# Node stages in groups of four columns, one folded router layernorm, two maxima for the top two

### Which function is being tuned?

```python
x = x + gnn_0(_layernorm(x), ...)
x = x + ffn_0(_layernorm(x)[None], ...)[0]     # h = x @ W_gat; graph attention; top 2 of 4; two experts per node
x = x + gnn_1(_layernorm(x), ...)
x = x + ffn_1(_layernorm(x)[None], ...)[0]

def ffn_1(x, gamma, beta, Wr, br, W1, b1, W2, b2):
    xn = (x - mu) * rsqrt(var + EPS) * gamma + beta
    logits = xn @ Wr + br                      # 8 experts
    top_vals, top_idx = top_k(logits, 2)
    w = softmax(top_vals)
    y = sum over e of (gelu(xn @ W1[e] + b1[e]) @ W2[e] + b2[e]) * w_full[..., e, None]
```

### What does the change do?

`NodeNorm` makes the layernorm group by group (four columns, seven groups), with the mean and variance combined by a second DVE operation for each column; ACT takes the root, and PE transposes and multiplies one group while DVE makes the next. In the router the two layernorms become one by a scale and a bias on the variance, and gamma and beta are applied by ACT as it copies the transposed columns; the rows stored for the experts are without them, so the second expert loop applies them at its copy of each transposed tile, by two operations of 128 columns for the one of 256. `top2_gates` finds the two best by two maxima, `route` makes its running sums by a scan and takes the slots from the two picks, `invert` makes its one-hot arrays in two halves and PE starts after the first; the expert of each tile is found while PE inverts. `block_z` keeps the layernorm as it was.

```diff
+NODE_GROUPS = tuple((j, min(j + 4, J)) for j in range(0, J, 4))
...
+class NodeNorm:
...
+    def begin(self, v, link, x, g):
+        j0, j1 = NODE_GROUPS[g]
+        for j in range(j0, j1):
+            v.bn_stats(self.st[:, j, :], x[:, j, :]).then_inc(link.sem, 1)
+        link.loop_end(j1 - j0)
+        v.wait_ge(link.sem, link.n)
+        for j in range(j0, j1):
+            v.bn_aggr(self.mv[:, j, :], self.st[:, j, :]).then_inc(link.sem, 1)
+        link.loop_end(j1 - j0)
+        v.wait_ge(link.sem, link.n)
+        v.tensor_scalar(self.var[:, j0:j1], self.mv[:, j0:j1, 1], self.scale, self.bias, ALU.mult, ALU.add).then_inc(self.var_ready, 1)
...
+    def root(self, act, g):
+        j0, j1 = NODE_GROUPS[g]
+        act.wait_ge(self.var_ready, g + 1)
+        act.activation(self.std[:, j0:j1], self.var[:, j0:j1], ACT.Sqrt).then_inc(self.std_ready, 1)
+    def end(self, v, link, xl, x, g):
+        j0, j1 = NODE_GROUPS[g]
+        v.wait_ge(self.std_ready, g + 1)
+        link(v.reciprocal(self.rstd[:, j0:j1], self.std[:, j0:j1]))
+        for j in range(j0, j1):
+            v.tensor_scalar(xl[:, j, :], x[:, j, :], self.mv[:, j, 0:1], self.rstd[:, j:j + 1],
+                            ALU.subtract, ALU.mult).then_inc(self.xl_ready, 1)
+def turn_group(pe, c, ps, xl_ready, ps_free, turned, g):
...
+    j0, j1 = NODE_GROUPS[g]
+    pe.wait_ge(xl_ready, j1)
+    for k in range(K):
+        if g:
+            pe.wait_ge(ps_free, (g - 1) * K + k + 1)
+        for j in range(j0, j1):
+            ins = pe.transpose(ps[k][:, (j - j0) * P:(j - j0 + 1) * P], c.xl[:, j, k * 128:(k + 1) * 128], c.ident[0:P, 0:P])
+        ins.then_inc(turned, 1)
...
+def copy_group(act, c, ps, ps_free, turned, g, scaled=None):
...
+    for k in range(K):
+        act.wait_ge(turned, g * K + k + 1)
+        to, of = c.xt[:, k, j0 * P:j1 * P], ps[k][:, 0:(j1 - j0) * P]
+        if scaled is None:
+            ins = act.copy(to, of)
+        else:
+            ins = act.activation(to, of, ACT.Identity, bias=scaled[:, 1, k:k + 1], scale=scaled[:, 0, k:k + 1])
+        ins.then_inc(ps_free, 1)
 
...
-def top2_gates(v, link, s, gates, chosen, t, big, tri, exp_in, exp_out, n_exp):
+def top2_gates(v, link, c, s, m2, exp_ready, exp_done):
...
-    s_i = spread(s, 3, [P, J, e, e])
-    s_k = spread(s, 2, [P, J, e, e])
-    rank, top, rsum = t[:, :, :, 0], t[:, :, 0, 1], t[:, :, 0, 2]
-    link(v.tensor_tensor(big, s_k, s_i, ALU.is_equal))
-    link(v.tensor_tensor(big.rearrange("p j i k -> p j (i k)"), big.rearrange("p j i k -> p j (i k)"),
-                         spread(tri, 1, [P, J, e * e]), ALU.mult))
-    link(v.tensor_reduce(rank, big, AX_X, ALU.add))
-    link(v.tensor_tensor(big, s_k, s_i, ALU.is_gt))
-    link(v.tensor_reduce(t[:, :, :, 3], big, AX_X, ALU.add))
-    link(v.tensor_tensor(rank, rank, t[:, :, :, 3], ALU.add))
-    link(v.tensor_scalar(rank, rank, 2.0, None, ALU.is_lt))
-    link(v.tensor_copy(chosen.rearrange("p e j -> p j e"), rank))
-    link(v.tensor_reduce(top, s, AX_X, ALU.max))
-    v.tensor_tensor(exp_in, s, spread(top, 2, [P, J, e]), ALU.subtract).then_inc(n_exp[0], 1)
-    v.wait_ge(n_exp[1], n_exp[2])
-    link(v.tensor_tensor(exp_out, exp_out, rank, ALU.mult))
-    link(v.tensor_reduce(rsum, exp_out, AX_X, ALU.add))
-    link(v.reciprocal(rsum, rsum))
-    link(v.tensor_tensor(gates.rearrange("p e j -> p j e"), exp_out, spread(rsum, 2, [P, J, e]), ALU.mult))
+    top, key, best, below = m2.top, m2.key, m2.best, m2.below
+    picks = [c.pick[:, i, 0:e, :].rearrange("p e j -> p j e") for i in range(2)]
+    wide = lambda ap: spread(ap, 2, [P, J, e])
+    def pick(i, score, t):
+        link(v.tensor_reduce(t, score, AX_X, ALU.max))
+        if i:
+            v.tensor_tensor(m2.gap[:], t, top[:, 0, :], ALU.subtract).then_inc(exp_ready, 1)
+        link(v.tensor_tensor(key[:], score, wide(t), ALU.is_equal))
+        link(v.tensor_tensor(key[:], key[:], spread(m2.order[:], 1, [P, J, e]), ALU.mult))
+        link(v.tensor_reduce(best[:], key[:], AX_X, ALU.max))
+        link(v.tensor_tensor(picks[i], key[:], wide(best[:]), ALU.is_equal))
+    for i in range(e):
+        ins = v.memset(m2.order[:, i:i + 1], float(e - i))
+    link(ins)
+    pick(0, s, top[:, 0, :])
+    link(v.scalar_tensor_tensor(below[:], picks[0], -3e38, s, ALU.mult, ALU.add))
+    pick(1, below[:], top[:, 1, :])
+    link(v.tensor_tensor(c.chosen[:, 0:e, :], c.pick[:, 0, 0:e, :], c.pick[:, 1, 0:e, :], ALU.add))
+    v.wait_ge(exp_done, 1)
+    link(v.tensor_scalar(best[:], m2.ratio[:], 1.0, None, ALU.add))
+    link(v.reciprocal(c.gate[:, 0, :], best[:]))
+    link(v.tensor_tensor(c.gate[:, 1, :], c.gate[:, 0, :], m2.ratio[:], ALU.mult))
...
 def block_gat_tables(nc, c, io):
...
-                transpose_nodes(pe, c, ps_turn, xl_ready, turn_free, turned)
-                pe.wait_ge(turn_free, TURNS)
+                def product(g):
+                    pe.wait_ge(turn_free, (g + 1) * K)
+                    for j in range(*NODE_GROUPS[g]):
+                        for k in range(K):
+                            ins = pe.matmul(ps_h[:, j * HX:(j + 1) * HX], c.xt[:, k, j * P:(j + 1) * P], w_gat[:, k, :],
+                                            start=(k == 0), stop=(k == K - 1))
+                    return ins
+                turn_group(pe, c, ps_turn, norm.xl_ready, turn_free, turned, 0)
                 pe.wait_ge(w_in, 48)
-                for j in range(J):
-                    for k in range(K):
-                        ins = pe.matmul(ps_h[:, j * HX:(j + 1) * HX], c.xt[:, k, j * P:(j + 1) * P], w_gat[:, k, :],
-                                        start=(k == 0), stop=(k == K - 1))
-                ins.then_inc(h_summed, 1)
+                for g in range(1, len(NODE_GROUPS)):
+                    turn_group(pe, c, ps_turn, norm.xl_ready, turn_free, turned, g)
+                    product(g - 1)
+                product(len(NODE_GROUPS) - 1).then_inc(h_summed, 1)
 
...
-                layernorm_stats(v, link, c.x, st, small, std[:], var_ready, 1, std_ready)
-                layernorm_apply(v, link, c.xl, c.x, small, xl_ready)
                 link(v.memset(c.most_of[:], -3e38))
+                norm.begin(v, link, c.x, 0)
+                for g in range(len(NODE_GROUPS)):
+                    if g + 1 < len(NODE_GROUPS):
+                        norm.begin(v, link, c.x, g + 1)
+                    norm.end(v, link, c.xl, c.x, g)
...
-def route(v, link, m, c, experts, tiles, scratch, count_ready, counted, ps_cnt):
...
+def route(v, link, c, experts, scratch, count_ready, counted, ps_cnt):
...
-    link(v.tensor_copy(run_a[:], chosen))
-    a, b, step = run_a, run_b, 1
-    while step < J:
-        link(v.tensor_copy(b[:, :, 0:step], a[:, :, 0:step]))
-        link(v.tensor_tensor(b[:, :, step:J], a[:, :, step:J], a[:, :, 0:J - step], ALU.add))
-        a, b, step = b, a, 2 * step
-    link(v.tensor_tensor(a[:], a[:], chosen, ALU.subtract))
+    link(v.memset(reset[:], 1.0))
+    link(v.memset(reset[:, :, 0:1], 0.0))
+    link(v.tensor_tensor_scan(flat(run[:]), flat(reset[:]), flat(chosen), 0.0, ALU.mult, ALU.add))
+    link(v.tensor_tensor(run[:], run[:], chosen, ALU.subtract))
     v.wait_ge(counted, 1)
 
     link(v.tensor_scalar(size[:], ps_cnt[:, e:2 * e], 127.0 - 63.5, 1.0 / 128, ALU.add, ALU.mult))
     link(v.tensor_scalar(size[:], size[:], ROUND, -ROUND, ALU.add, ALU.add))
-    link(v.memset(start[:], 0.0))
-    for i in range(1, e):
-        link(v.tensor_tensor(start[:, i:i + 1], start[:, i - 1:i], size[:, i - 1:i], ALU.add))
+    link(v.tensor_tensor_scan(start[:], c.ones[:, 0:e], size[:], 0.0, ALU.mult, ALU.add))
+    link(v.tensor_tensor(start[:], start[:], size[:], ALU.subtract))
+    link(v.scalar_tensor_tensor(before[:], start[0:P, :], 128.0, ps_cnt[0:P, 0:e], ALU.mult, ALU.add))
+    link(v.tensor_tensor(run[:], run[:], spread(before[:], 2, [P, e, J]), ALU.add))
+    for i in range(2):
+        link(v.tensor_tensor(used[:], run[:], c.pick[:, i, 0:e, :], ALU.mult))
+        link(v.tensor_reduce(slot[:, i, :], used.rearrange("p e j -> p j e"), AX_X, ALU.add))
+def expert_of_tile(v, link, c, experts, tiles, start, later, passed, expert_of, known):
+    e = experts
     link(v.tensor_tensor(later[:], spread(start[0:1, 1:e], 1, [1, tiles, e - 1]),
                          spread(c.row[0:1, 0:tiles], 2, [1, tiles, e - 1]), ALU.is_le))
     link(v.tensor_reduce(passed[:], later[:], AX_X, ALU.add))
     link(v.tensor_copy(expert_of[:], passed[:]))
-    link(v.tensor_scalar(start[:], start[:], 128.0, None, ALU.mult))
-    link(v.tensor_tensor(before[:], start[0:P, :], ps_cnt[0:P, 0:e], ALU.add))
-    link(v.tensor_tensor(a[:], a[:], spread(before[:], 2, [P, e, J]), ALU.add))
-    link(v.tensor_tensor(a[:], a[:], chosen, ALU.mult))
-    link(v.tensor_reduce(slot[:, 1, :], a.rearrange("p e j -> p j e"), AX_X, ALU.max))
-    link(v.tensor_scalar(b[:], chosen, -1e6, 1e6, ALU.mult, ALU.add))
```

(181 more changed lines are left out.)

22 lines of the change are left out of this document (12 added, 10 removed).

### What does the profiler show before the change?

How to read it: one execution, slowest core, us unless ns; L and a number is a source line. 1 busy time by engine, 2 the same in 40 slices (tenths; PEclk the granted TensorE clock), 3 DMA queues, 4 the chain that set the end, 5 groups by cost and what they waited for, 6 DMA issues and landing times. The chain is left out here.

```text
span 1893.9 us, 28774 instructions
## 1 busy us (share of the span) xinstructions
PE 1225.8 (65%) x8026; PEld 893.1 (47%) x8027; DVE 1344.2 (71%) x2897; ACT 317.7 (17%) x738; POOL 910.1 (48%) x913
## 2 busy tenths in 40 slices
PE   1555255888888289994443767666666505499991
PEld 0455243444443178994333333334434305399991
DVE  6899837999998667775746888766666794644444
ACT  1100100000000034441210111111111001144440
POOL 0000027777774056662247777777777400155550
PEclk9666556999999689997675998877777655699996
DMA  5041022111113034446369543333444252022227
GB/s 141 21 144 63 29 68 38 31 34 35 34 31 111 12 95 135 135 131 171 114 200 361 130 107 107 107 106 107 107 107 107 62 206 68 23 70 71 70 66 214
DMA packets 80332, 187.93 MB, mean 99 GB/s; under 512 B 21204, under 2 KB 39503, under 8 KB 78310
## 3 DMA queue, kind: packets, MB, share of 16 engines
q0 software_dynamic: 38960, 86.81, 17.9%
q1 hardware_dynamic: 41290, 100.27, 17.0%
HBM read 156.06 MB, written 31.36 MB: 99 GB/s over the span
## 5 line engine op out<-in xcount | busy, mean ns | idle before, releaser
L1568 POOL DMA_INDIRECT windows_ring<-z_table,tables_src_i x415 | 397.2, 957 | 163.8 <-issue 123.2
L1592 PE MATMUL windows_part<-windows_ring,windows_prob 128*125 128x257 f32 x830 | 317.4, 517 | 155.2 <-DVE windows_acc L1685 138.2
L1592 PEld LDWEIGHTS windows_part<-windows_ring,windows_prob 128*125 128x125 f32 x830 | 181.2, 246 | 291.2 <-issue 268.7
L708 POOL DMA_INDIRECT gat_edges_ring<-h_table,gat_edges_src_i x256 | 250.2, 977 | 88.2 <-issue 77.7
L750 PE MATMUL gat_edges_ps_sum<-gat_edges_payload,gat_edges_hi_hot 128*125 128x500 f32 x512 | 240.3, 626 | 58.9 <-DVE gat_edges_payload L829 58.8
L1115 POOL DMA_INDIRECT L_ffn_xs<-x_rows,L_ffn_from_i x108 | 120.8, 1119 | 244.8 <-DVE L_ffn_to_i L968 212.5
L1153 PEld LDWEIGHTS L_ffn_ps_h<-L_ffn_xs_t,L_ffn_w_now 128*128 128x128 f32 x1728 | 210.6, 194 | 17.2 <-issue 6.8
L1153 PE MATMUL L_ffn_ps_h<-L_ffn_xs_t,L_ffn_w_now 128*128 128x128 f32 x1728 | 215.4, 278 | 4.6 <-DVE L_ffn_xs_t L1219 4.5
L1163 PE MATMUL L_ffn_ps_y<-L_ffn_w_all,L_ffn_hidden_s 128*128 x864 | 204.0, 379 | 0.0
L1126 POOL DMA_INDIRECT y_rows<-L_ffn_y,L_ffn_to_i x108 | 126.6, 1172 | 146.1 <-DVE L_ffn_y L1226 146.1
L1685 DVE TENSOR_TENSOR windows_acc<-windows_part,windows_acc 125x257 f32 x415 | 176.8, 426 | 21.7 <-issue 5.8
(11 more groups left out here) (425 smaller groups left out, 1500.0 us busy)
## 6 DMA issues: line engine op xcount, KB each, us to landing
windows_dst_line<-dst_line_dram SPq DMA_DIRECT2D x24, 576.0 KB, 6.8
gcn_hi_line<-hi_line_dram SPq DMA_DIRECT2D x10, 1250.0 KB, 6.2
L_ffn_attr<-in_edge_attr_dram SPq DMA_DIRECT2D x50, 250.0 KB
L_ffn_w_all<-in_L_ffn_W_dram SPq DMA_DIRECT2D x24, 512.0 KB
gat_edges_hi_line<-hi_line_dram SPq DMA_DIRECT2D x32, 250.0 KB
windows_ring<-z_table,tables_src_i POOLq DMA_INDIRECT x415, 2.8
L_ffn_y_back<-y_rows SPq DMA_DIRECT2D x10, 560.0 KB
gat_edges_ring<-h_table,gat_edges_src_i POOLq DMA_INDIRECT x256
```

What stands on the lines that cost most here:

```text
L708: pool.indirect_dma_start(ring[:, slot, u, :], None, c.h_table, at).then_inc(gathered[slot], 16)
L1568: pool.indirect_dma_start(ring[:, s, u, :], None, c.z_table, at).then_inc(gathered[s], 16)
L1592: ins = pe.matmul(part[bank][:, 0:D + 1], prob[:, half, u, :], ring[:, s, u, 0:D + 1], start=True, stop=True)
```

### What were the times without the change?

| quantity | before |
|---|---|
| median of three runs | 1903.91 us |
| the profiled execution's own time | 1895.71 us |
| its span in the profile | 1893.9 us |
| busy PE, PEld, DVE, ACT, POOL | 65%, 47%, 71%, 17%, 48% |
| mean granted TensorE clock | 0.797 |
| first stage of the change (`block_gat_tables`) begins on DVE | 214.00 us |
| its product is copied out (L615) | 256.41 us |
| first top two: first and last start (L885, L552) | 633.42 and 639.82 us |
| first `route`: first and last start (L896, L930) | 641.49 and 651.21 us |
| router, eight transposes of a group on PE (L510) | 1.93 us |
| one pair rank of the router's five 1600-wide operations | 1.82 us |
| second expert loop, a tile on PE in the chain: down, up, transposes | 1.73, 1.78, 0.22 us |
| the same loop, DVE copy of one transposed tile (L1219) | 0.44 us |
| granted clock, router stage from 1515 to 1570 us | 0.50 |
| granted clock in the last six of 40 slices (second expert loop and end) | 0.6, 0.9 five times |

### What happened to the run time?

The kernel now needs 3.7% less time.

The changed kernel takes 1834.98 us, the median of four runs (1831.17 to 1835.23), against 1904.53 us for the kernel before (1899.88 to 1905.93): a ratio of 0.9634 with a 95% interval of 0.9613 to 0.9655, so 3.7% faster. The forecast of 1822 us was 13 us low, inside its range. The profiled executions took 1831.17 and 1895.71 us.

The account below looks back on a forecast made before the run. The prediction took single-engine stretches, mainly DVE's, to bound the changed stages, with PE hidden in the groups. Savings of 45 + 11.5 + 6.3 + 1.4 + 9 + 6 + 3.6 - 0.6 = 82 us gave 1822 us, range 1804 to 1844.

Parts of the forecast that it names:

- the removed DVE work lies on the path: All changed stages: one engine works while the rest wait, so nearly all the change removes lies on the path.
- PE's part hides under DVE in the groups: Grouped stages: PE needs some 3.4 us a group against 3.9 on DVE, so it hides.
- the forecast 31 and 30.5: GAT table stage to its product in 31 us, 11.5 less; router to its score in about 30.5, 45 less.
- the sum of 82: Whole kernel: savings of 45, 11.5, 6.3, 1.4, 9, 6 and 3.6 us, minus 0.6, make 82 us.
- the 5.5 us that the forecast itself added: Router's grouped stage: about 5.5 us of PE work trail after DVE's pass.
- The price of DVE's part: Router, DVE's one pass: 8.3 us statistics, 8.2 applying, an estimated 8 combining and small operations, about 25 us.
- Top two and slots: Routing: top two save 6.3 us (eight experts) and 1.4 (four); scan and slots save 9 and 6.
- half the inversion hides: Inversion in each mixture: half of its 3.9 us hides, about 1.8 us less in each.
- the scaled copies cost the loop only 0.6 us: Second expert loop: two DVE operations a tile fit beside the 1.73 us down product; only two tiles pay, 0.6 us.
- The way to slower that was named: Second expert loop: longer DVE copies make PE wait, its clock falls, some 190 us more, near 2010 us; slower 0.02.
- The forecast's 0.9: Second expert loop: PE's granted clock taken as 0.9, which could fall to the router stage's 0.5.
- the row store is out of the way: Before the second expert loop: the row store starts after the weights have landed and ends before the first fetch.

### Why was the prediction right in direction and 13 us too low?

The main cause of the gain is work taken off the vector engine where it stood alone on the path. In the router the score came 75.5 us after the first statistics; with the second layernorm alone folded away it came after 57.3, with gamma and beta moved as well after 42.7, and in the whole change after 38.4. With these two removals alone the kernel took 1871.17 us, 30.9 less than before. The new top two, slots and inversion alone made it 26.2 us faster (1875.45 us), and the changed layernorm stages with the moved scale alone 39.7 (1861.98 us); the product of the two ratios, 0.965, lies within the interval of the whole (0.9613 to 0.9655, at 1834.98 us). The overlap of PE and DVE in groups gave some 4 us in each stage, where the forecast counted on 11 to 12.

- *That the removed DVE work lies on the path*: right. The second pass over the router's nodes, 18.7 us by its own rows in the kernel before, gave 18.2 when it alone was folded away.
- *That PE's part hides under DVE in the groups*: wrong, and this is the step that cost the accuracy. The forecast gave PE 3.4 us a group, eight transposes at 1.9 us together and eight narrow products at 0.19 us each, against 3.9 on DVE. But it took the 0.19 us of one record for a whole product. The narrow product is 25 columns in two halves of the features, 50 multiplications, and its trace has 100 records, two for each, where a transpose has one. A group of four columns has 16 records: 3.4 us of product and 1.9 of transposes, in part beside each other, 4.93 us a group. DVE's own pace is 3.43 us. So PE paced both stages, at 38.3 and 38.4 us in place of the forecast 31 and 30.5: 7.4 and 7.9 us less saved, 15.3 of the 17 us by which the sum of 82 missed the 65.5 found in the stages. Shown from both sides: with half the product left out each stage fell to 28.4 us, with DVE's work unchanged; with the product moved behind all transposes the groups also ran at DVE's pace, and the router took 45.6 us. The rows of the kernel before could have told: its router has 12.1 us of transposes and 19.0 of product on PE. With the 5.5 us that the forecast itself added for the time when PE has nothing to hide under, that is an estimate of 36.5 us.
- *The price of DVE's part*: too high, 25 us where 21.4 were measured. This error pulled the other way: with PE out of the way a stage takes 28.4 us and not 30.5. So the miss of 15.3 us is what is left after the two were set against each other. It was luck that the whole missed by 13 us and not by more.
- *Top two and slots*: right. They gave 7.4 and 8.7 us against the forecast 6.3 and 9 for eight experts, 2.0 and 5.6 against 1.4 and 6 for four. One price was off by its own count: fifteen operations of about 0.4 us are 6.0 us and not the 7.6 that the forecast put down, and the new top two took 6.5.
- *That half the inversion hides, 1.8 us in each mixture*: wrong in size, 0.3 us in the second mixture and 1.1 in the first. Two things took it back. The halves are not half as long: one of the four DVE operations takes 0.94 us for 1400 elements and took 0.95 for 2800, so DVE works 8.7 us in place of 7.5 in the second mixture, and PE waits 1.79 us between the halves. And in the second mixture PE's second half takes 2.51 us at a granted clock of 0.50, more than half of the 3.90 us that the whole took before at a mean of 0.65; in the first mixture, at 0.50 before and after, 2.35 is half of 4.51 but for 0.1 us. The Trainium skill's page "VectorE: DVE Perf Modes", section "What auto-detection actually checks", has two of the faster modes of a single-source operation hang on the outermost lengths of its source and destination, both even or equal. The 0.94 beside 0.95 us fits that if the source counts as one run of 1400 and the destination, which has gaps, as 25 rows where it had 50; no run here changed that length alone.
- *That the scaled copies cost the loop only 0.6 us*: right. The loop grew by 0.8 us; a pair of copies takes 0.73 us and ends 0.8 us before PE wants it. The way to slower that was named, a PE that waits in each tile and loses its clock, did not happen: the granted clock in the loop is 1.00, before and after. The forecast's 0.9 for it was a slice's digit 9, which stands for 0.9 or more.
- *That the row store is out of the way*: right. In the changed router the transfers of weights and rows end by 1544 us, and the first fetch of the loop starts at 1573.

The window views show the clock and the busy engines, here of the changed kernel (GAT tables, router, second half of the second inversion, second loop: window, its length, busy time and instructions of PE, PEld, DVE, ACT and POOL, granted clock, DMA share, GB/s):

```profile
214.70:253.00 38.30, 31.23 (x150) 30.76 (x150) 21.36 (x89) 9.43 (x22) 0.00 (x0) 0.50 0.27 85
1506.30:1544.60 38.30, 31.48 (x151) 30.94 (x151) 21.33 (x89) 13.42 (x24) 0.00 (x0) 0.50 0.96 331
1568.30:1570.90 2.60, 2.57 (x26) 2.41 (x26) 1.19 (x4) 0.00 (x0) 0.00 (x0) 0.50 0.00 0
1580.00:1789.00 209.00, 208.09 (x1444) 196.00 (x1443) 101.11 (x219) 98.52 (x251) 107.05 (x106) 1.00 0.21 67
```

and of the kernel before, the GAT stage, the rise of the clock in it, the end of its transposes, its product whole and in two parts, the rise and the fall in the router, the second inversion and the second loop:

```profile
214.00:256.40 42.40, 28.99 (x150) 26.82 (x150) 18.15 (x59) 8.63 (x16) 0.00 (x0) 0.58 0.24 77
232.00:232.30 0.30, 0.30 (x4) 0.23 (x3) 0.30 (x3) 0.12 (x1) 0.00 (x0) 0.88 0.00 0
232.60:236.90 4.30, 2.94 (x21) 1.94 (x18) 0.12 (x2) 3.48 (x8) 0.00 (x0) 1.00 0.93 310
236.90:256.30 19.40, 19.37 (x100) 19.28 (x100) 0.00 (x0) 0.00 (x0) 0.00 (x0) 0.55 0.30 97
236.90:238.90 2.00, 1.97 (x18) 1.98 (x19) 0.00 (x0) 0.00 (x0) 0.00 (x0) 1.00 1.02 397
238.90:256.30 17.40, 17.40 (x84) 17.30 (x83) 0.00 (x0) 0.00 (x0) 0.00 (x0) 0.50 0.22 63
...
1573.40:1573.80 0.40, 0.11 (x1) 0.00 (x0) 0.00 (x0) 0.40 (x2) 0.00 (x0) 0.86 1.11 320
1576.60:1577.00 0.40, 0.40 (x6) 0.40 (x5) 0.00 (x0) 0.00 (x0) 0.00 (x0) 0.90 1.11 384
...
1632.20:1636.10 3.90, 3.85 (x51) 3.77 (x51) 0.00 (x0) 0.00 (x0) 0.00 (x0) 0.65 0.00 0
1645.00:1853.00 208.00, 207.39 (x1443) 195.68 (x1442) 84.24 (x164) 98.68 (x251) 106.90 (x106) 1.00 0.22 67
```

PE's busy time, 31 us, is the largest in each grouped stage, and DVE's 21 us leave it room. In the GAT stage PE's busy time even grew, from 29.0 us to 31.2 for the same work, at a mean clock of 0.58 before and 0.50 after. The step from the stages to the whole is not exact: when half the product was left out and both grouped stages became 10 us shorter, only 9.3 of the 20 us came through in the trace and 12.5 in the median, and what took the rest is open.

### What carries over to other kernels?

When two engines are to work beside each other in groups, add up each engine's whole work for the stage, by the total of its own records before the change, and not by a count of operations times a record's mean, since one operation can show as two records. The larger total, with the start and the tail, estimates the stage: here 31 us of PE, 5.5 before it can begin and 1.6 of gaps and copies made 38.3. Look at the granted clock of those records too, since the new order of work may have another. Work removed from the engine that stands alone is worth its own rows; overlap is worth only what the second engine has left. Before splitting an operation in two, price the half from a row of its size, since a half can take as long as the whole.

### What did the runs show of the hardware that was not expected?

In both grouped stages the granted clock stayed at 0.50 for all of 38.3 us, the lower of the two levels (1.2 GHz), though PE is busy for 31 us of them. In the kernel before, the GAT stage's transposes came back to back, and the clock rose to 1.00 (2.4 GHz) 6.1 us after the first of them. The narrow product followed 0.4 us behind the last transpose, and 2.0 us into its 19.4 us of unbroken records the clock fell to 0.50 and stayed there; the 0.55 of its window is a mean of the two levels. The router of the kernel before did the same, up after 5.9 us of transposes and down 2.4 us into the product. With the products put behind all transposes, and these at DVE's pace with pauses, the clock never rose, and the router's product took 21.0 us. The Trainium skill's page "TensorE: Matmul & The Clock Gate", section "What's actually happening", has the clock held low by default and released by activity of the engine. Here unbroken records of the narrow product did not even keep the upper level, and 31 us of transposes and products by turns did not reach it; why, no run here shows.

At the upper level eight transposes took 1.04 us in the kernel before, in place of 1.9, and 18 records of the narrow product 1.97 us, where 84 took 17.40 at the lower. An estimate from these rows: at the upper level a group would take about 2.8 us on PE (1.04, and 16 records at 0.11), under DVE's 3.43, and each stage would end near the 28 us of the run with half the product.
